# Weighted sums kept undivided and divided once per batch; transposed scores ahead of the weighted sum in some steps

## The diff under test

The weighted sums of all 16 units are kept as they come out of the transpose, in one buffer `o_raw`. DVE no longer divides them per unit; it takes one reciprocal of all 128 sums per row and batch in a new `snap` task of its own, and POOL's `snap` multiplies the weighted sums, the squares and the means by it before it goes on as before. POOL's per-unit statistics now only add and copy, and no longer wait for DVE. DVE writes the four tiles of `v_next` with one instruction instead of four. In a step that follows one with a side task of cost 9 or more, PE issues the transposed scores before the weighted sum. Left out of the diff below: the counts of the chain semaphores, a removed semaphore, and a temporary that shrinks by one row.

```diff
--- before
+++ after
@@ -62,7 +62,7 @@
         + [("fc1", c, j) for c in range(NC) for j in range(2)] + [("gelu1",)]
         + [("fc2", c) for c in range(NC)] + two("next") + [("gelu2",)])
 ENGINES = {
-    "msplit": ("pool",), "mrow": ("dve",), "unit": ("dve", "pool"), "vcopy": ("pool",), "hcopy": ("pool",), "snap": ("pool", "act"),
+    "msplit": ("pool",), "mrow": ("dve",), "unit": ("dve", "pool"), "vcopy": ("pool",), "hcopy": ("pool",), "snap": ("dve", "pool", "act"),
     "std": ("act",),
     "win": ("pe", "dve"), "hid1": ("pe", "dve"), "hid2": ("pe", "dve"), "logit": ("pe", "act", "pool"),
     "alpha": ("pe", "dve", "pool"), "attT": ("pe", "act"), "wo": ("pe", "dve"), "ln2": ("dve", "pool"),
...
@@ -208,8 +208,8 @@
         mrow = sb("mrow", [P, 32], BF16)
 
         v_next, v_cur = sb("v_next", [P, T, H * VW]), sb("v_cur", [P, T, H * VW + 32 - VW])
-        o_t = sb("o_t", [P, QC])
-        o_all = sb("o_all", [P, U, T, HD])
+        o_raw = sb("o_raw", [P, U, QC])
+        o_units = o_raw[:, :, :].rearrange("p u (t c) -> p u t c", t=T)
         recip, mean_all, sq_all, dif_all = (sb(n, [P, U, T]) for n in ("recip", "mean_all", "sq_all", "dif_all"))
 
 
...
@@ -221,7 +221,7 @@
         alpha_w = sb("alpha_w", [NW, 2, T * H])
         alpha_q = sb("alpha_q", [P, T * H])
         odif, o2 = sb("odif", [P, T, P]), sb("o2", [P, T, P])
-        att = sb("att", [P, T, P])
+        att = odif
         chan = sb("chan", [P, L])
         h_next, h_cur, h2 = sb("h_next", [P, T, P]), sb("h_cur", [P, T, P]), sb("h2", [P, T, P])
         x2 = sb("x2", [P, T, P])
...
@@ -409,14 +408,14 @@
                               qst[:, u % RING, 512 * c:512 * c + 512])
                 last.then_inc(s_st, 1)
 
-            def weighted(i, n, count=True):
+            def weighted(i, n, count=True, phase="body"):
 
                 m = (n - LAG_V) % STEPS
                 h, t = m // T % H, m % T
                 if count:
                     pe.wait_ge(s_exp, i * STEPS + max(n, 1))
                     if t == 0:
-                        pe.wait_ge(s_ot, i * U + n // T + 1)
+                        wait_side(pe, phase, i, "dve", ("unit", n // T))
                     if m == 0:
                         wait_side(pe, "body", i, "pool", ("vcopy", 0))
                     if m == 6 * T:
...
@@ -551,14 +550,18 @@
                 i = group * E + e
                 for n in range(STEPS):
                     scores(i, n)
-                    weighted(i, n)
-                    scores_t(i, n)
+                    if any(COST.get(tk[0], 0) >= 9 for tk in STEP[(n - 1) % STEPS]):
+                        scores_t(i, n)
+                        weighted(i, n)
+                    else:
+                        weighted(i, n)
+                        scores_t(i, n)
                     for tk in STEP[n]:
                         task("body", i, tk)
             for n in range(LAG_V):
                 if n < LAG_T:
                     scores_t(NB, n)
-                weighted(NB, n)
+                weighted(NB, n, phase="tail")
             for tk in TAIL:
                 task("tail", NB, tk)
 
...
@@ -713,19 +716,12 @@
                 nc.vector.tensor_reduce(rowmin[:, r, t:t + 1], ps_s[:, n % 2, :], axis=AX, op=ALU.min)\
                     .then_inc(s_min, 1)
 
-            def divide(phase, i, j):
-
-                u = (j - 2) % U
+            def collect(phase, i, j):
+
                 if j == 2:
                     wait_side(dve, phase, i, "pool", ("snap",))
                 dve.wait_ge(s_pv, i * STEPS + T * j + LAG_V % T + 2)
-                nc.vector.transpose(o_t[:, :], ps_o[:, 0:QC]).then_inc(s_ot, 1)
-                dve.wait_ge(s_ot, i * U + j + 1)
-                o = o_t[:, :].rearrange("p (t c) -> p t c", t=T)
-                chain(i, nc.vector.reciprocal(recip[:, u, :], o[:, :, HD]))
-                nc.vector.tensor_tensor(mean_all[:, u, :], o[:, :, HD], recip[:, u, :], ALU.mult)
-                return nc.vector.tensor_tensor(o_all[:, u, :, :], o[:, :, 0:HD],
-                                               recip[:, u, :].unsqueeze(2).to_broadcast([P, T, HD]), ALU.mult)
+                return nc.vector.transpose(o_raw[:, (j - 2) % U, :], ps_o[:, 0:QC])
 
             def moments(i, src, k):
                 for t in range(T):
...
@@ -752,7 +748,11 @@
                     last = nc.vector.transpose(mrow[:, :], mparts[:, :, :].rearrange("p c t -> p (c t)"))
                 elif kind == "unit":
                     wait_own(dve, phase, i, "dve", tk)
-                    last = divide(phase, i, tk[1])
+                    last = collect(phase, i, tk[1])
+                elif kind == "snap":
+                    w("pool", None)
+                    wait_own(dve, phase, i, "dve", tk)
+                    last = nc.vector.reciprocal(recip[:, :, :], o_units[:, :, :, HD])
                 elif kind == "win":
                     last = nc.vector.tensor_copy(winm[:, :], bank[0:H * 8, 0:T * NW])
                 elif kind == "hid1":
...
@@ -793,10 +793,9 @@
                     k = 4 * tk[1]
                     if k == 0 and phase == "body":
                         w("pool", ("vcopy", 1))
-                    for q in range(4):
-                        last = nc.vector.tensor_copy(
-                            v_next[:, k + q, :].rearrange("p (h c) -> p h c", h=H)[:, :, 0:HD],
-                            four[:, q, :].rearrange("p (h c) -> p h c", h=H))
+                    last = nc.vector.tensor_copy(
+                        v_next[:, k:k + 4, :].rearrange("p q (h c) -> p q h c", h=H)[:, :, :, 0:HD],
+                        four.rearrange("p q (h c) -> p q h c", h=H))
                 last.then_inc(side_sem["dve"], 1)
 
 
...
@@ -861,13 +860,11 @@
 
                 u = (j - 2) % U
                 r = u % RING
-                wait_side(pool, phase, i, "dve", ("unit", j))
                 pool.wait_ge(s_sq, i * STEPS + max(T * (j - 2) + T + 2, 2))
                 if j == 2:
                     wait_side(pool, phase, i, "act", ("snap",))
                 tt(dif_all[:, u, :], rowmin[:, r, :], negmax[:, r, :], ALU.add)
-                chain(i, tt(sq_all[:, u, :], sumsq[:, r, :], recip[:, u, :], ALU.mult))
-                return tt(sq_all[:, u, :], sq_all[:, u, :], recip[:, u, :], ALU.mult)
+                return copy(sq_all[:, u, :], sumsq[:, r, :])
 
             def normalise(i, dst, src, k):
 
...
@@ -917,13 +914,9 @@
                     last = copy(h_cur[:, :, :], h_next[:, :, :])
                 elif kind == "snap":
                     if phase == "body":
-                        w("pe", None)
-                    oa = o_all[:, :, :, :].rearrange("p u t d -> p t u d")
-                    heads = lambda t: t[:, :, :].rearrange("p t (h d) -> p t h d", h=H)
-                    tt(heads(odif), oa[:, :, 0:H, :], oa[:, :, H:U, :], ALU.subtract)
-                    copy(heads(o2), oa[:, :, H:U, :])
+                        w("pe", ("embT", 1))
+                    w("dve", tk)
                     flat = lambda t: t[:, :, :].rearrange("p u t -> p (u t)")
-
                     def feature(f, fn):
                         for a in range(2):
                             last = fn(gin[:, :, :, 4 * a + f].rearrange("p t h -> p h t"), a)
...
@@ -934,12 +927,21 @@
 
                     def of2(k, a):
                         return gtmp[:, k, U * T // 2 * a:U * T // 2 * (a + 1)].rearrange("p (h t) -> p h t", h=H)
+                    tt(mean_all[:, :, :], o_units[:, :, :, HD], recip[:, :, :], ALU.mult)
+                    chain(i, tt(gtmp[:, 2, :], flat(sq_all), flat(recip), ALU.mult))
+                    feature(2, lambda dst, a: copy(dst, of(recip, a)))
                     feature(0, lambda dst, a: ts(dst, of(mean_all, a), 1.0 / L, 1.0, ALU.mult, ALU.mult))
-                    feature(2, lambda dst, a: copy(dst, of(recip, a)))
+                    tt(gtmp[:, 2, :], gtmp[:, 2, :], flat(recip), ALU.mult)
                     chain(i, tt(gtmp[:, 1, :], flat(mean_all), flat(mean_all), ALU.mult))
-                    chain(i, ts(gtmp[:, 2, :], gtmp[:, 1, :], 1.0 / L, 1.0, ALU.mult, ALU.mult))
-                    chain(i, tt(gtmp[:, 1, :], flat(sq_all), gtmp[:, 2, :], ALU.subtract))
-                    chain(i, ts(gtmp[:, 3, :], gtmp[:, 1, :], 1.0 / (L - 1), 0.0, ALU.mult, ALU.max))
+                    chain(i, ts(gtmp[:, 1, :], gtmp[:, 1, :], 1.0 / L, 1.0, ALU.mult, ALU.mult))
+                    chain(i, tt(gtmp[:, 1, :], gtmp[:, 2, :], gtmp[:, 1, :], ALU.subtract))
+                    ts(gtmp[:, 3, :], gtmp[:, 1, :], 1.0 / (L - 1), 0.0, ALU.mult, ALU.max)
+                    heads = lambda t: t[:, :, :].rearrange("p t (h d) -> p t h d", h=H)
+                    for dst, a in ((odif, 0), (o2, 1)):
+                        last = tt(dst[:, :, :].rearrange("p t (h d) -> p h t d", h=H), o_units[:, H * a:H * a + H, :, 0:HD],
```

(12 more changed lines are left out.)

## The program it belongs to

```python
# 16 batches of 1024 tokens; D = 128, 8 heads of 16; the tower around it:
h = tok(x)                    # gather, 6 gated convolutions of width 3, two projections
h = h + attn(layernorm(h))
h = h + ffn(layernorm(h))     # layernorm, 8 experts by position, two exact gelus

# attn, b batches, H heads, l = 1024 keys and queries
attn1 = softmax(einsum('bhqd,bhkd->bhqk', q1, k1) * scale)
attn2 = softmax(einsum('bhqd,bhkd->bhqk', q2, k2) * scale)
gate_in = window_stats(attn1), window_stats(attn2)   # mean, std, max, min of rows, means over 4 rows
alpha = sigmoid(mlp(gate_in))                        # one number per head and 4 rows
fused = alpha * attn1 + (1 - alpha) * attn2
out = einsum('bhqk,bhkd->bhqd', fused, v) @ Wo
```

## The kernel as it stood

| what | value |
|---|---|
| time, median of 3 runs | 6217.39 us (6208.71 to 6222.02) |
| profiled execution | 6226.16 us, span 6224.3 us |
| PE, DVE, ACT, POOL busy | 5356.3, 5267.4, 5207.6, 2425.0 us (86, 85, 84, 39%) |
| chain that ended last | PE 56%, DVE 15%, issue 12%, ACT 9%, POOL 3% |
| DVE max and min of a scores tile, each x2048 | 1218 and 1213 ns |
| DVE idle before the max | 710.0 us, of it 610.3 us ended by PE's scores |
| ACT exponentials of both tiles, x2048 and x2060 | 1121 and 1029 ns |
| PE busy in scores, weighted sums, transposed scores, side work `ps_w` from the convolutions | 1304.4, 1388.4, 1311.8, 1189.8 us |

### Profiler output for the unedited kernel

One profiled execution on the slowest core, in us unless ns is written; L12 is line 12 of the kernel. 1 busy time (PEld: TensorE's weight loads), 2 busy tenths in 40 slices (PEclk: granted clock), 3 DMA queues, 4 the chain that ended last, 5 costly groups with the idle time before them and its releaser, 6 DMA issues.

```text
span 6224.3 us, 118934 instructions
## 1 busy us (share of the span) xinstructions
PE 5356.3 (86%) x34070; PEld 2474.3 (40%) x34070; DVE 5267.4 (85%) x6524; ACT 5207.6 (84%) x7937; POOL 2425.0 (39%) x4629
## 2 busy tenths in 40 slices
PE   5988989889897988989889898988979889897986
PEld 4443424334243443424334243443424334343443
DVE  1988889888898988889888898988889888898983
ACT  2988888888897888888889897888879889897884
POOL 6424344242433424344342433424344342433422
PEclk8999999999999999999999998999999999999997
DMA  1001010010101001010010101001010010101000
GB/s 37 18 21 27 17 30 19 20 27 21 26 19 30 17 22 27 17 30 19 20 27 23 25 19 29 19 21 27 17 30 19 20 27 22 25 19 29 19 21 13
DMA packets 165053, 142.11 MB, mean 23 GB/s; under 512 B 89196, under 2 KB 108268, under 8 KB 164140
## 3 DMA queue, kind: packets, MB, share of 16 engines
q1 hardware_dynamic: 159100, 124.09, 8.7%
q0 software_dynamic: 4352, 8.92, 0.7%
q10 hardware_dynamic: 816, 0.02, 0.0%
HBM read 21.26 MB, written 8.91 MB: 5 GB/s over the span
## 4 chain that ended last, share of the span: by engine, by line
PE 56%; DVE 15%; issue 12%; ACT 9%; POOL 3%; another core or an unknown queue 1%; SPq 1%; DMA 1%; ACTq 1%; DVEq 0%; POOLq 0%
PE ps_w L387 22%; PE ps_o L387 12%; PE ps_t L387 12%; PE ps_s L387 10%; DVE rowmin L713 7%; DVE negmax L708 5%; ACT junk L576 4%; ACT exps L582 1%; SPq L329 1%; DVE bn L732 1%; DVE o_t L722 1%; ACT hpre L631 1%; ACT stage L586 1%; ACT L576 1%
## 5 line engine op out<-in xcount | busy, mean ns | idle before, releaser
L708 DVE TENSOR_REDUCE negmax<-ps_s 128x1 f32<-128x1024 f32 x2048 | 2494.2, 1218 | 710.0 <-PE ps_s L387 610.3
L576 ACT ACTIVATE junk<-ps_s,negmax 128x1024 bf16<-128x1024 f32 x2048 | 2295.3, 1121 | 297.4 <-DVE rowmin L713 280.4
L713 DVE TENSOR_REDUCE rowmin<-ps_s 128x1 f32<-128x1024 f32 x2048 | 2483.7, 1213 | 0.0
L582 ACT ACTIVATE exps<-ps_t 128x1024 f32<-128x1024 f32 x2060 | 2120.5, 1029 | 349.7 <-PE ps_t L387 235.2
L387 PE MATMUL ps_s<-kst,qst 96*128 96x512 bf16 x4096 | 1304.4, 401 | 554.9 <-ACT junk L576 481.4
L387 PE MATMUL ps_o<-exps,v_cur 128*32 128x256 f32 x16512 | 1388.4, 410 | 157.0 <-DVE o_t L722 126.7
L387 PE MATMUL ps_t<-qst,kst 99*128 99x512 bf16 x4120 | 1311.8, 402 | 90.2 <-ACT exps L582 81.3
L387 PE MATMUL ps_w<-xc,cw 128*128 128x256 f32 x4704 | 1189.8, 390 | 0.0
L387 PEld LDWEIGHTS ps_w<-xc,cw 128*128 128x128 f32 x4704 | 919.7, 196 | 217.8 <-issue 9.5
L387 PEld LDWEIGHTS ps_s<-kst,qst 96*128 96x128 bf16 x4096 | 346.8, 101 | 1142.5 <-ACT junk L576 881.4
L387 PEld LDWEIGHTS ps_o<-exps,v_cur 128*32 128x32 f32 x16512 | 333.1, 110 | 1120.0 <-issue 611.0
(11 more groups left out here) (178 smaller groups left out, 4138.9 us busy)
## 6 DMA issues: line engine op xcount, KB each, us to landing
qst<-part SPq DMA_DIRECT2D x1542, 32.0 KB, 2.0
kst<-part SPq DMA_DIRECT2D x1542, 32.0 KB, 2.0
qst<-mrow SPq DMA_DIRECT2D x1028, 1.5 KB
out_dram<-z SPq DMA_DIRECT2D x17, 512.0 KB, 3.2
fc1s<-in_fc_w SPq DMA_DIRECT2D x17, 256.0 KB
fc2s<-in_fc_w SPq DMA_DIRECT2D x17, 256.0 KB
cw<-in_conv_w SPq DMA_DIRECT2D x1, 2304.0 KB
att<-in_table,idx POOLq DMA_INDIRECT x136
```

Source lines behind the costliest of these rows:

```text
L576: nc.scalar.activation(junk[:, n % 2, :], ps_s[:, n % 2, :], ACT.Exp, bias=negmax[:, r, t:t + 1], accum_out=sumsq[:, r, t:t + 1]).then_inc ...
L582: nc.scalar.activation(exps[:, n % RING, :], ps_t[:, :, :].rearrange("p c q -> p (c q)"), ACT.Exp, scale=0.5).then_inc(s_exp, 1)
L708: nc.vector.tensor_reduce(negmax[:, r, t:t + 1], ps_s[:, n % 2, :], axis=AX, op=ALU.max, negate=True)\
L713: nc.vector.tensor_reduce(rowmin[:, r, t:t + 1], ps_s[:, n % 2, :], axis=AX, op=ALU.min)\
```

## Expected

The prediction took a ring of three nearly equally busy engines (PE, DVE, ACT), the limiting one changing from step to step. It summed 6217 - 112 - 8 - 15 + 25 = 6107 us, forecast 6110 us, range 6040 to 6190.

## Timing with the edit

Change in run time: +0.8%.

The changed kernel takes 6269.28 us, median of 9 runs (6263.48 to 6281.92), against 6220.37 us for the kernel before in 10 runs (6208.71 to 6230.08): ratio 1.008, 95% interval 1.007 to 1.009. It is slower by 49 us, where 6110 us was forecast, outside the range of 6040 to 6190.

The account below looks back on a forecast made before the run.

Parts of the forecast that it names:

- The order of PE's work: Swapped order on PE: ACT starts exponentials about 0.6 us earlier behind heavy work, PE's waits before weighted sums filled; gain 15 us.
- 55% of the division lay on the path: DVE's reciprocal, mean and division per unit: 0.55 of 204 us counts on the path, a gain of 112 us.
- PE's 129 waits for the transpose: PE waited in 129 of 258 units, so DVE was taken as late in about half when the division began.
- The sum of DVE's work: DVE loses some 210 us: 204 us of division work and 14 us of copies, less about 5 us for the new reciprocal.
- The copies of v: Merged copies on DVE: perhaps 0.4 us off each of 34, 14 us of work, of which 8 us counted as gain.
- The reciprocal of 128 elements: New DVE reciprocal per batch: gives back about 0.3 us x 17 = 5 us of DVE's saved work.
- The snapshot: POOL's snapshot grows about 4.5 us per batch, with a convolution behind it; charged 1.5 us x 17 = 25 us.
- The way to the other side: PE limits, DVE idles more before its maximum, snapshot holds others 3 us per batch; about 6250 us; chance of slower 0.07.

## Looking back

### Why the prediction was wrong

- **The order of PE's work was put down as a gain of 15 us, and it is the main cause of the slowdown.** With the old order (weighted sum ahead of the transposed scores in every step) put back in the changed kernel the time was 6195.45 us against 6269.28 us, so the new order costs 74 us; in the kernel before, the new order alone took it from 6224.81 to 6308.28 us. The prediction saw only that ACT gets its input 0.6 us earlier and that PE has work in place of a wait. This gain exists: three steps of a batch that stand behind a unit's transpose became 0.28 us shorter each, 13 us in 16 batches. Two costs that the prediction did not have are larger, each some 41 us over the 16 batches by the lengths of the steps.
- **The first is what stands next to what on PE.** Behind the four narrow strips of the weighted sum no weights are loaded ahead: the next load begins together with its own matmul. In the old order that was the load for the transposed scores, 0.11 us for two in bf16. In the new order it is the first load of a float32 side task, which before began 0.21 to 0.22 us early and was hidden. A convolution step with the new order lasts 2.93 us in place of 2.84, an expert step 2.50 in place of 2.41, and PE has no idle time in either. This holds for 28 steps of a batch. With the new order kept but the side task moved between transposed scores and weighted sum, these steps gave back 2.0 of their 2.5 us per batch, and the convolution step was 2.84 us again.
- **The second is a wait for ACT.** The transposed scores wait for one exponential more than the weighted sum does. Where a step with the new order follows one with the old (steps 9, 19, 23, 44 and 51 of a batch), PE stood idle for 0.31 to 0.40 us ahead of them in nearly every batch of the changed kernel, and never with the old order; the five steps together last 15.6 us in place of 13.0 at full clock. Of this 0.09 us in a step can be the first cost again. The split is read from traces; no run took this wait away alone. With the side task moved the wait stayed, and the whole kernel took 6207.17 us, 62 us less, of which some 32 us are the 28 steps.
- A part of the 74 us is TensorE's clock. Step 51 was granted the lower level in 9 of 16 batches of the changed kernel and in 1 with the old order, and lasted 4.81 us in place of 3.17 then, about 13 us in all. PE's busy time in the convolutions, 1242.9 us against 1180.9 us with the old order, holds this too. Whether the new order brings the lower clock there, or only chance, is open.
- With the new order kept only in the 18 steps per batch that have it and no side task of PE, the kernel took 6186.06 us; kept only in the 62 with one, 6305.68 us. So the whole cost lies in steps with a side task, but both costs do, and these two runs do not tell them apart.
- The Trainium skill, page "TensorE: Matmul & The Clock Gate", section "The mechanism", says that TensorE can pull a weight load ahead of matmuls in flight when it goes to row groups that do not conflict, or to the background weight buffer. The trace agrees behind a full-width matmul (0.21 to 0.22 us ahead); behind the 32-column strips that use all 128 rows the traces of all three orders have nothing ahead.
- **That 55% of the division lay on the path (112 us) was wrong.** All of the change but the order, so division, merged copies, reciprocal and snapshot together, saved 29 us. PE's 129 waits for the transpose were read as units at which DVE is the late engine, so that all of DVE's work there counts. But PE waits for the transpose, which stayed, and the division came behind it, in the time in which PE does its weighted sum, transposed scores and side task. Two steps at a unit took 5.71 us with the division and 5.72 us without it: the first became 0.64 us shorter and the second as much longer. Where mostly light side work follows it did pay: steps 104 to 119 of a batch became 1.1 us shorter (in the mean of 15 batches), 17 us over the 16 batches. How much of the rest belongs to the division is open, since in the profiled executions steps 23, 24, 51 and 82 together were 1.5 us per batch shorter too, and were at the lower clock for less time without the division. That the transpose is what held PE was shown by doing it between maximum and minimum, without the division and with the old order: the two steps fell to 5.24 us, PE's wait for it from 126.2 to 41.2 us, and the kernel from 6195.45 to 6169.66 us.
- The sum of DVE's work was some 40 us too large: 154 us less busy time and 18 us less idle time ahead of the reciprocals and means, against some 210 us. Three terms were mis-sized. From the end of the transpose to the end of the division it was 0.71 us per unit in the mean, 182 us in all, and not 204, because instructions that follow each other overlap (a division starts at 2185.87, before the mean's end at 2185.95). The copies of v gave 6 us (busy 28.8 and 22.6 us) and not 14, for the same reason, though one copy took 0.685 us for 4 x 0.277. The reciprocal of 128 elements, put at 0.3 us, took 0.95 us.
- The snapshot, charged with 25 us, cost little. Steps 16 to 22, from the one with DVE's reciprocal of 0.95 us to the one behind the square root, were 0.4 us longer per batch than before with the old order kept, 7 us in all. Steps 16 to 31 together were 0.2 us shorter, but by 0.6 us of steps 23 and 24, which were at the lower clock in 3 of 16 batches before and in none without the division.
- The way to the other side that the prediction named was that PE is the real limit, that DVE's saved time turns into more idle time, and that the longer snapshot holds the others, 6250 us. The first half was right: DVE's idle time before its maximum rose from 710.0 to 915.7 us. But the loss did not come from the snapshot; it came from PE's order, so that 6250 lies near the measured 6269.28 us by luck.

### What to carry to other kernels

Reordering two matmul groups on the engine that sets the pace changes two things at once: which weight loads are hidden, and which wait for another engine comes first in line. Write down the neighbours and the waits of every group in both orders, look at the first step in which the order changes by itself, and keep a group of narrow strips ahead of one whose weights load quickly. When an engine waits for an instruction of another, the work up to that instruction is on the path, and what follows it in the same task need not be: with heavy work of PE behind it, removing the division left a pair of steps as long as it was, and moving the transpose ahead shortened the pair by 0.47 us. Compare pairs of steps, not single ones, before a shortened step is booked as a gain, and compare the granted clock of a step before its length is put down to a wait.

### What was not expected of the hardware

- Behind the 128x32 strips the idle time of the weight loads is 0.41 us whichever group follows: transposed scores, side task or scores. At full granted clock a 128x128 load of a convolution in float32 took 187 to 193 ns in the convolution stretch, in bf16 a 96x128 load 100 ns in the mean of the launch, and a 128x32 load in float32 still 105 ns at least.
- The mean granted clock of the changed kernel (0.938) and of the same with the old order (0.937) were alike, and yet a single step took 3.17 us at the upper level and 4.81 us at the lower: which step the lower level meets is not seen in the mean.
- The reciprocal on DVE took 204 ns for 8 elements per row and 953 ns for 128, so (953 - 204) / 120 = 6.2 ns per element; multiplying 128 elements took 283 ns. The Trainium skill, page "VectorE: DVE Perf Modes", section "First, the fixed hardware budget", says that the reciprocal is an iterative division with a repeat count of 8 on the pipe; the trace agrees in so far as 6.2 ns per element is at least 2.8 times the multiplication's 283 / 128 = 2.2 ns.
